# Cross-attention and mixture of experts: score and maximum products in 32-column strips at slots without transposes, and the sorted rows cleared late

### Which function is being tuned?

```python
# x (8, 256, 512), ctx_512 (8, 256, 128), float32; 32 query heads, 8 key/value heads of 16
def _L0_xattn_ref(q, k, v):
    ...
    scores = jnp.einsum('bkgsd,bktd->bkgst', qh, kh) / scale
    weights = jax.nn.softmax(scores, axis=-1)
    out = jnp.einsum('bkgst,bktd->bkgsd', weights, vh)
    ...
def _moe_forward(...):            # 2048 tokens, 8 experts, top 2, hidden size 352
    scores = jax.nn.softmax(x @ gate_w, axis=-1)
    topk_w, topk_idx = jax.lax.top_k(scores, K)
    ...
    routed = jnp.einsum('teh,ehd,te->td', g, w_down, comb)
    shared = jax.nn.silu(x @ sw_gate) * (x @ sw_up) @ sw_down
    out = (routed + shared).reshape(b, s, d)
x = x + _L0_xattn_ref(_layernorm(x), ctx_512, ctx_512)
x = x + _L0_ffn_ref(_layernorm(x), ...)
```

### What does the change do?

The scores and the maximum products are written as four products of 32 columns of the stationary operand each, into the four quarters of the PSUM partitions, at slots that have no job of transposes; at others they stay whole. The score and the first maximum pair of a slot follow the slot before, the second maximum pair follows its own slot. x_sorted is cleared in two parts in batch 6 and six parts in batch 7, none in batches 0 to 5; the wait for the clears goes from the end of attention to ahead of the scatters. The router's weights are loaded in batch 7 ahead of the clears.

```diff
--- before.py
+++ after.py
@@ -42,6 +42,9 @@
 
 SLOT_TILES = (TOP * T) // P + NE - 1
 LOOP_TILES = 4
+
+WHOLE = (slice(0, P),)
+STRIPS = tuple(slice(c, c + 32) for c in range(0, P, 32))
 ZERO_TILES = -(-SLOT_TILES // B)
 SLOT_ROWS = ZERO_TILES * B * P
 NA = NT // 2
@@ -101,6 +104,9 @@
 
 
 
+
+
+CLEARED_IN = {B - 2: (0, 1), B - 1: (2, 3, 4, 5, 6, 7)}
 
 JOBS = (
     (0, "max_b", 0),
@@ -125,6 +131,13 @@
     return None, 0
 
 
+def tiling_behind(slot, n):
+
+    transposes = job_at(slot, n)[0] is not None
+    routes = n == B - 1 and slot >= 2 * KV - ROUTED_IN_TURN - 1
+    return WHOLE if transposes or routes else STRIPS
+
+
 def job_before(slot, n):
 
     here = [(job, away) for s, job, away in JOBS if s < slot and 0 <= n + away < B]
@@ -136,7 +149,7 @@
     return there[-1]
 
 
-def attention(nc, x_res, ident, ident_bf, ln2, x, ctx512, q_scr, k_scr, xg, sh, sl, shared_src, gate_w, exps):
+def attention(nc, x_res, ident, ident_bf, ln2, x, ctx512, q_scr, k_scr, xg, sh, sl, shared_src, gate_w, exps, zero, cleared):
...
@@ -332,14 +344,15 @@
                 if n + 2 < B:
                     read_stack(b + 2, n + 2, 1)
 
-                sp.dma_start(xg[bass.ds(b * ZERO_TILES * P, ZERO_TILES * P), :].rearrange("(p t) (f e) -> p (t f) e", p=P, f=4),
-                             zero[:].unsqueeze(1).to_broadcast([P, 4 * ZERO_TILES, E // 4])).then_inc(cleared, 16)
+                if n == B - 1:
+                    sp.wait_ge(weights_cleared, 1)
+                    sp.dma_start(router_w[:, :, 0:NE], gate_w.rearrange("(c p) e -> p c e", p=P)).then_inc(router_loaded, 16)
+                for part in CLEARED_IN.get(n, ()):
+                    sp.dma_start(xg[part * ZERO_TILES * P:(part + 1) * ZERO_TILES * P, :].rearrange("(p t) (f e) -> p (t f) e", p=P, f=4),
+                                 zero[:].unsqueeze(1).to_broadcast([P, 4 * ZERO_TILES, E // 4])).then_inc(cleared, 16)
 
             sp.wait_ge(zero_set, 1)
             each_batch(sp, turn)
-            sp.wait_ge(weights_cleared, 1)
-            sp.dma_start(router_w[:, :, 0:NE], gate_w.rearrange("(c p) e -> p c e", p=P)).then_inc(router_loaded, 16)
-            sp.wait_ge(cleared, 16 * B)
 
         @block.gpsimd
         def _(pool):
@@ -856,7 +869,7 @@
                 bank_free(before, b + b_away)
                 do_job(name, b + away, n + away)
 
-            def score_for_max(b, n, k, st, pairs=(0, 1)):
+            def score_for_max(b, n, k, st, pairs, tiling):
 
                 if st == 0 and k % HALF == 0 and 0 in pairs:
                     pe.wait_ge(stack_ready[k // HALF], 32 * b + 32)
@@ -865,11 +878,12 @@
                     if ni >= 2:
                         pe.wait_ge(max_taken, i - 1)
                     for j in range(2):
-                        last = nc.tensor.matmul(ps_max[:, pair, j], q_stack[0:ROWS, n % 2, G * k + 2 * pair + j, st * P:(st + 1) * P],
-                                                k_stack[0:ROWS, n % 2, k, :], start=True, stop=True)
+                        for strip in tiling:
+                            last = nc.tensor.matmul(ps_max[strip, pair, j], q_stack[0:ROWS, n % 2, G * k + 2 * pair + j, st * P + strip.start:st * P + strip.stop],
+                                                    k_stack[0:ROWS, n % 2, k, :], start=True, stop=True)
                     last.then_inc(max_scored, 1)
 
-            def score(b, n, k, tc):
+            def score(b, n, k, tc, tiling):
 
                 u, nu = 16 * b + 2 * k + tc, 16 * n + 2 * k + tc
                 if tc == 0 and k % HALF == 0:
@@ -877,8 +891,9 @@
                 if nu >= 2:
                     pe.wait_ge(exp_done, u - 1)
                 for pair in range(2):
-                    last = nc.tensor.matmul(ps_score[:, tc, 2 * pair:2 * pair + 2, :], k_stack[:, n % 2, k, tc * P:(tc + 1) * P],
-                                            q_stack[:, n % 2, G * k + 2 * pair:G * k + 2 * pair + 2, :], start=True, stop=True)
+                    for strip in tiling:
+                        last = nc.tensor.matmul(ps_score[strip, tc, 2 * pair:2 * pair + 2, :], k_stack[:, n % 2, k, tc * P + strip.start:tc * P + strip.stop],
+                                                q_stack[:, n % 2, G * k + 2 * pair:G * k + 2 * pair + 2, :], start=True, stop=True)
                 last.then_inc(scored, 1)
 
             def weigh(b, n, k, tc):
@@ -965,9 +980,11 @@
             def turn(b, n):
                 for k in range(KV):
                     for tc in range(ST):
-                        score(b, n, k, tc)
+                        slot = 2 * k + tc
+                        before = tiling_behind(slot - 1, n) if slot or n == 0 else tiling_behind(2 * KV - 1, n - 1)
+                        score(b, n, k, tc, before)
                         if n + 1 < B:
-                            score_for_max(b + 1, n + 1, k, tc, (0,))
+                            score_for_max(b + 1, n + 1, k, tc, (0,), before)
                         else:
                             router_beside(2 * k + tc)
                         if k >= 1:
@@ -975,7 +992,7 @@
                         elif n >= 1:
                             weigh(b - 1, n - 1, KV - 1, tc)
                         if n + 1 < B:
-                            score_for_max(b + 1, n + 1, k, tc, (1,))
+                            score_for_max(b + 1, n + 1, k, tc, (1,), tiling_behind(slot, n))
                         job(2 * k + tc, b, n)
 
             each_batch(pe, turn)
@@ -1197,7 +1214,7 @@
             nc.vector.tensor_copy(self.ends[:], end[0:1]).then_inc(self.plan_ready, 1)
 
 
-def feed_forward(nc, tiles, routed, exps, x_res, ident, ln2, shared_w, slots, plan, ends, xg, y, y_stored, out, weights_out, expert_w):
+def feed_forward(nc, tiles, routed, exps, x_res, ident, ln2, shared_w, slots, plan, ends, xg, y, y_stored, cleared, out, weights_out, expert_w):
 
 
     mean, rstd = ln2
@@ -1343,6 +1360,7 @@
 
 
                 pool.wait_ge(slots_ready, 1)
+                pool.wait_ge(cleared, 16 * B)
                 for t in range(NT):
                     scatter(t, t % 2)
 
@@ -1701,10 +1719,12 @@
         plan, ends = sb("plan", [1, SLOT_TILES + LOOP_TILES, 2], I32), sb("ends", [1, NE], I32)
         sh, sl = sb("shared_high", [P, SETS, W_COLS], F32R), sb("shared_low", [P, SETS, W_COLS], F32R)
 
+        zero = sb("zero", [P, E // 4])
+        cleared = ctx.enter_context(nc.semaphore("cleared"))
         attention(nc, x_res, ident, ident_bf, (mean2, rstd2), x, ctx512, q_scr, k_scr, xg, sh, sl, (sw_gate, sw_up, sw_down),
-                  gate_w, exps)
+                  gate_w, exps, zero, cleared)
         y_stored = [ctx.enter_context(nc.semaphore(f"y_stored{i}")) for i in range(2)]
-        common = (x_res, ident, (mean2, rstd2), (sh, sl), slots, plan, ends, xg, y, y_stored)
+        common = (x_res, ident, (mean2, rstd2), (sh, sl), slots, plan, ends, xg, y, y_stored, cleared)
         feed_forward(nc, (0, NA), True, exps, *common, None, top_w, (w_gate, w_up, w_down))
         feed_forward(nc, (NA, NT - NA), False, None, *common, out.rearrange("b s e -> (b s) e"), top_w, None)
```

More of the change, by code:

```diff
@@ L185, in attention @@
         stage = sb("sh_stage", [P, 2, UP_AT])
-        zero = sb("zero", [P, E // 4])
         router_w = k_part[:].rearrange("p t s -> p (t s)").bitcast(F32)[:, 0:EC * 32].rearrange("p (c e) -> p c e", e=32)
@@ L216, in attention @@
         ones_set = sem("ones_set")
-        zero_set, cleared, ident_set = sem("zero_set"), sem("cleared"), sem("ident_set")
+        zero_set, ident_set = sem("zero_set"), sem("ident_set")
         high_loaded, stage_loaded, weights_split = [sem(f"sh_high_loaded{i}") for i in range(PIECES)], [sem(f"sh_stage_loaded{i}") for i in range(2)], sem("sh_split")
```

### What does the profiler show before the change?

How to read it: one execution, slowest core, us unless ns; L and a number is a source line. 1 busy time by engine, 2 the same in 40 slices (tenths; PEclk the granted TensorE clock), 3 DMA queues, 4 the chain that set the end, 5 groups by cost and what they waited for, 6 DMA issues and landing times. The chain is left out here.

```text
span 810.0 us, 15654 instructions
## 1 busy us (share of the span) xinstructions
PE 739.3 (91%) x4924; PEld 563.0 (70%) x4925; DVE 461.9 (57%) x931; ACT 283.6 (35%) x430; POOL 336.9 (42%) x355
## 2 busy tenths in 40 slices
PE   1569899999999887899999999999999999799996
PEld 1223444444444345889999999999999998699996
DVE  6998788888889773753433333333333333255554
ACT  1016667767676752232312222222222222121120
POOL 3345356356464622722563166267071500222221
PEclk9999999999999997999999999999999999899999
DMA  8895566667696402641344487687376521224343
GB/s 308 206 301 150 142 169 199 166 183 214 163 282 168 135 2 97 195 167 78 163 147 150 122 248 222 206 242 229 138 218 202 171 79 40 78 94 127 120 126 104
DMA packets 115478, 132.65 MB, mean 164 GB/s; under 512 B 6032, under 2 KB 88464, under 8 KB 115440
## 3 DMA queue, kind: packets, MB, share of 16 engines
q1 hardware_dynamic: 90000, 72.12, 30.7%
q0 software_dynamic: 25440, 60.04, 24.4%
HBM read 82.85 MB, written 49.02 MB: 163 GB/s over the span
## 5 line engine op out<-in xcount | busy, mean ns | idle before, releaser
L596 DVE TENSOR_REDUCE maxes<-ps_max 128x2 f32<-128x512 f32 x224 | 149.9, 685 | 24.9 <-PE ps_max L868 22.6
L520 ACT ACTIVATE probs<-ps_score 128x1024 f32<-128x1024 f32 x128 | 131.1, 1024 | 73.9 <-PE ps_score L880 72.4
L1441 DVE TENSOR_TENSOR hiddena<-ps_ua,gateda 128x352 f32<-128x352 f32 x55 | 28.9, 525 | 173.8 <-ACT gateda L1398 173.8
L868 PE MATMUL ps_max<-k_stack,q_stack 96*128 96x256 bf16 x448 | 87.7, 278 | 6.6 <-DMA k_stack<-k_scr 3.4
L868 PEld LDWEIGHTS ps_max<-k_stack,q_stack 96*128 96x128 bf16 x448 | 33.9, 98 | 83.1 <-DVE maxes L596 35.1
L1039 POOL TENSOR_TENSOR w_lowa<-stagea,w_higha 128x1408 fp32r<-128x1408 f32 (+2 forms) x32 | 81.3, 2542 | 23.9 <-DMA w_higha<-in_L_ffn_w_gate_dram 23.2
L1398 ACT ACTIVATE gateda<-ps_ga 128x352 f32<-128x352 f32 x55 | 25.5, 463 | 181.8 <-PE ps_ua L1574 181.8
L893 PE MATMUL ps_out<-probs,v_aug 128*32 128x256 f32 x1024 | 81.6, 391 | 7.0 <-ACT out_t L513 7.0
L880 PE MATMUL ps_score<-q_stack,k_stack 98*128 98x512 bf16 x256 | 78.0, 386 | 1.3 <-DVE maxes L601 1.3
L1402 ACT ACTIVATE h_higha<-ps_ha 128x384 fp32r<-128x384 f32 x55 | 27.0, 491 | 101.8 <-PE ps_ha L1583 101.8
L1374 POOL DMA_INDIRECT y_inb<-y_sorted,slots x32 | 30.3, 948 | 74.9 <-DVE resultb L1479 69.5
(11 more groups left out here) (225 smaller groups left out, 1722.7 us busy)
## 6 DMA issues: line engine op xcount, KB each, us to landing
q_stack<-q_scr SPq DMA_DIRECT2D x16, 768.0 KB, 6.0
x_sorted<-zero SPq DMA_DIRECT2D x8, 1280.0 KB, 9.0
x_ina<-x_sorted SPq DMA_DIRECT2D x39, 256.0 KB, 2.7
y_sorted<-to_sorta SPq DMA_DIRECT2D x39, 256.0 KB, 2.1
q_scr<-q_part SPq DMA_DIRECT2D x8, 768.0 KB, 3.6
stagea<-in_L_ffn_w_gate_dram POOLq DMA_DIRECT2D x8, 704.0 KB, 4.8
stagea<-in_L_ffn_w_up_dram POOLq DMA_DIRECT2D x8, 704.0 KB, 5.9
w_higha<-in_L_ffn_w_gate_dram POOLq DMA_DIRECT2D x8, 704.0 KB, 5.7
```

The source lines that it names most:

```text
L520: nc.scalar.activation(probs[:, k % 2, tc], ps_score[:, tc], ACT.Exp, scale=SCALE).then_inc(exp_done, 1)
L596: nc.vector.tensor_reduce(maxes[:, k // HALF, st, h:h + 2], ps_max[:, pair], AX_X, ALU.max).then_inc(max_taken, 1)
L868: last = nc.tensor.matmul(ps_max[:, pair, j], q_stack[0:ROWS, n % 2, G * k + 2 * pair + j, st * P:(st + 1) * P], k_stack[0:ROWS, n % 2, k, ...
L1441: nc.vector.tensor_tensor(hidden[:, 0:HID], ps_u[:, 0:HID], gated[:], ALU.mult).then_inc(hidden_ready, 1)
```

### How long did it take before?

| what | us |
|---|---|
| time, median of 3 runs | 812.48 (812.44 to 812.62) |
| profiled execution: its own time | 811.76 |
| its span | 810.0 |
| PE busy | 739.3 (91%) |
| DVE busy | 461.9 (57%) |
| ACT busy | 283.6 (35%) |
| GpSimd (POOL) busy | 336.9 (42%) |
| clears of x_sorted: first and last issue | 87.9 and 272.2 |
| a clear, 1280 KB, median from issue to landing | 9.0 |
| first scatter into x_sorted | 356.8 |

### What was expected?

TensorE was taken as the bound, busy 28.84 of 30 us between 180 and 210 us. From 812.5 us, 11.3 saved on changes of form and 3 given back to VectorE waits made 804 us, range 798 to 813.

### Faster or slower?

The edit saved 0.99% of the run time.

The changed kernel takes 803.72 us (802.44 to 806.61 in four runs) against 812.55 us; the ratio is 0.9901, 95% interval 0.9875 to 0.9926. It is 8.8 us faster. The profiled execution, the slowest of the four, took 806.61 us with a span of 804.9.

A forecast was written before the change was run, and what follows sets the result against it.

The forecast's parts named there:

- this term: Attention slots without transposes: 14 changes of form fewer a batch, 0.21 us a slot, saving 11.3 us in all.
- The wait for VectorE: Shortened attention slots: two 685 ns reductions want 1.37 us of a 1.34 us slot, giving back 3 us.
- the first term: Saving from fewer changes between whole products and strips in attention: 1.5 us a batch, 11.3 us in all.
- The step that failed: Earlier batches without clears: worth little, as TensorE's waits on DMA are short; nothing counted.
- The rival that did not come: Score or maximum pairs in strips take a fifth longer, 0.18 us in some 50 slots: about 815 us; slower 0.13.

The follow-up runs named there:

- the repeated run: The changed kernel as it is, timed again against the kernel before, on the same chip as the clears-behind-the-context-load run: 803.51 us, ratio 0.9902.

### Why was the prediction right?

The prediction was 804 us in a range of 798 to 813; measured were 803.72 us, ratio 0.9901 (0.9875 to 0.9926). The main cause was forecast: TensorE, the bound during attention, loses time each time it goes from products over the whole array to products in 32-column strips and back, and the change leaves out most of these changes at slots without transposes. One of its steps missed, and two of its terms came out smaller. These errors cancel, so the forecast is nearer than its working deserves: it expected 8.3 us from the strips and nothing from moving the clears, while moving the clears alone gave 2.5 us and the strips about 5.5 us on top of it (8.0 us for both, by the repeated run). That 804 was hit to 0.3 us is luck.

**What is paid for is the change of form.** In the kernel before, a maximum pair ahead of the weighing in strips stepped on after 0.31 us, and ahead of another whole product after 0.23; the weighing stepped on after 0.58 us to a whole product. With strips all around, these steps are 0.22 and 0.44 us, and a slot without transposes falls from 1.55 to between 1.31 and 1.33 us, or to 1.45 us in two of seven. The proof against "strips are quicker" is the kernel in which only the scores were in strips, with whole maximum products about them: more strips than before, but more changes too, and it took 820.84 us, 1% more than before, its slot 1.77 us. The two added changes in a slot cost 0.22 us. The Trainium skill, in *TensorEngine Tiling (Array Packing)*, section Key Properties, says that a switch of the tiling mode drains TensorE; by these steps the trace agrees.

**The size of this term was too high.** Forecast were 1.5 us a batch and 11.3 us in all. With the late clears in both kernels, batch 3, from the weighing of its third slot on, fell from 29.56 to 28.33 us, 1.23 us a batch, and the last weighing inside the slots came 7.4 us sooner (291.68 to 284.30), or 5.6 us by the profile of the repeated run (286.12). Five of the seven slots gained 0.22 to 0.24 us. At the other two the weighing needs a fresh bank: there the step into it is 0.34 us instead of 0.22, as it waits for ScalarE's copy of the bank, which the shorter slot has overtaken, and the gain is 0.10 us. The first slot of the batch, whose job waits for VectorE's split of the maxima, became 0.14 us longer. ScalarE, and not only VectorE's reductions, takes part of the gain back. And not every batch, counted from 0, gained as much: batch 5 gained 0.1 us in the first profile, where the score at its end waited 0.7 us for the sent maxima, and the last batch 0.6 us.

**The wait for VectorE was real and small.** The forecast gave back 3 us because two reductions of 685 ns fill a slot of 1.34 us. Waits of TensorE for reductions rose from 0.7 to 2.1 us, 1.4 us more; slots of 1.31 us, shorter than two reductions, show that VectorE's work of one slot can slip into the longer one behind it. The term's excess and the first term's cancel in part: 11.3 - 3 = 8.3 us was forecast for the strips, 5.6 to 7.4 us is what they gave in attention.

Moving the clears behind the last loads was expected to leave them done before the first scatter, and it did: the last was issued at 282.9 us and none took over 15.0 us to land, the first scatter came at 351.5 us, and nothing waited for them.

**The step that failed: "the clears' absence is worth little; I count nothing".** With whole products everywhere, moving the clears alone gave 2.5 us on the chip (809.39 against 811.88 us) and 1.9 us in the profile. And with the strips it is worth more: the strips alone, the clears in each batch as before, took 808.6 us, only 3.3 us under the kernel before. The forecast read the present wait, 2.4 us in the kernel before, and took it for the price. But the context's load is issued in the batch that needs it, and a clear stood right ahead of it in SyncE's order. The sending of the maxima took 3.68 us to issue behind it instead of 0.65, and the load was issued 3.0 us later. That issue was as slow before the change (3.51 us), but a TensorE that arrives sooner waits longer: 6.3 us in five waits with the strips alone, and behind the longest of them the granted clock was 0.66 for 5 us. What mattered was the order, not the bytes: with a clear in every batch as before, but issued behind the context's load, and the strips, the kernel took 802.73 us, as fast as the change at 803.51 us on the same chip. Why an issue takes so long behind a clear, no row tells. The Trainium skill, in *DMA: Bandwidth & Descriptors*, section Queues, rings and completion order, says that on each DMA engine descriptors are consumed in ring order, and that SyncE has one such ring on each of the 16 engines; the two placements of the clear agree with it.

**The rival that did not come.** The forecast feared that four times the instructions would make a pair or a score in strips a fifth longer. Eight strips of 512 columns step on after 0.43 us and eight of 256 after 0.22, as two whole products do. The count of instructions seems to have a price, but another one: with strips in every slot the kernel took 813.56 us, while batch 3, measured as above and behind the pauses, took 28.18 us, 0.15 us less than in the change. TensorE paused 5.0, 2.6 and 1.4 us for nothing that the profile shows, the longest where the loop over two batches turns, and the page's instruction queue moved 44 packets instead of 28; behind the pauses the clock fell. The changed kernel is not free of this either: in its repeated run TensorE paused 1.41 us for nothing shown. That code arrives late is inferred from these rows and not isolated. The Trainium skill, in *Runtime: NRT & Kernel Launch*, section Instruction fetch mechanics, gives TensorE room for 2048 instructions and says that a taken branch to a page outside the buffered window has to fetch first. By an estimate from this page and the counts of products, that loop, with 128 products for scores, 256 for maxima, 128 for weighing and 30 transposes in each of two batches, and as many weight loads, holds 2168 instructions, over that room; in the changed kernel it is 1520. This can bear on the pause where the loop turns; the others fell elsewhere.

**A place for strips that was overlooked.** The forecast counted 32 changes of form in a batch and two in every slot with a job. The transposes of the split maxima, in two of these nine slots, are in the form of the strips themselves (128*32), so such a slot has four. The second of them takes 1.87 us in the change and 1.31 us with strips all around, though the slot behind it then takes 1.68 us instead of 1.45. Strips at these two slots, and at no others with a job, might have gained more; no run tried it.

**Between the attention part and the end, one profile hides part of the gain.** In the changed kernel's profiled execution attention ended 9.3 us sooner, but the first load of sorted tokens came only 5.3 us sooner (413.5 against 418.8 us). The repeated run of the same kernel ended attention 1.8 us later and still reached that load at 410.4 us. Two differences show between 329 and 335 us: TensorE waited 1.92 us for a mask from VectorE where the repeated run has 0.24 us, and the clock was 0.83 between 330 and 340 us where the repeated run has 1.00. First the changed kernel's profile, busy time and clock:

```profile
330.00:340.00 10.00, 9.07 (x45) 8.08 (x46) 4.95 (x15) 1.38 (x3) 4.24 (x6) 0.83 1.14 348
```

Then the repeated run's:

```profile
330.00:340.00 10.00, 9.74 (x57) 8.65 (x56) 6.88 (x22) 2.54 (x5) 4.85 (x7) 1.00 1.06 319
```

The 3.1 us between the two (413.5 and 410.4) are a difference of executions, not of the kernel; what started it is not shown.

### What carries over to other kernels?

Where TensorE sets the pace, count the changes between whole products and products in column strips: here each pair of them cost 0.21 to 0.24 us, and writing the neighbours in the same form removed it at no cost in their own time. Look at the form of the small products too: a transpose with a stationary operand of 32 columns is itself in the form of a strip. Put strips only where they save a change, since each strip is an instruction more. And before work is made to arrive sooner, look at what is issued just ahead of the transfer that it will meet: a large transfer with no hurry belongs behind the small one that the next stage needs.

### What did the runs show of the hardware?

- A step from whole products into 32-column strips takes 0.08 to 0.09 us more than one without a change, and a step out of strips 0.12 to 0.14 us more; a slot takes 1.31 us with no such pair of changes, 1.55 us with one and 1.77 us with two.
- Eight strip products of 32 columns by 256 rows, with their weight loads, take the 0.22 us of two whole products: about 28 ns a product, without a loss.
- Behind a clear of 1280 KB in SyncE's order the issue of the next transfer took 3.68 us instead of 0.65 us.
- After a pause of TensorE of 5.0 us the clock fell: the mean from 155 to 165 us was 0.69, and 0.50, the lower of its two levels (1.2 GHz), from 155 to 160 us; a score in strips stretched from 0.62 to 1.05 us. Behind a pause of 1.41 us the clock was 0.50 for 3 us in one profile, and behind one of 1.45 us it stayed at 1.00 in another.
